# Four graph layers on one core: attention merges three chunks behind, with exponentials in PSUM; in the passes the one-hots are built ahead and the counts alternate with the dense products

### What does this kernel compute?

```python
h = max(layernorm(x), 0); x = x + L0(h)    # edge filter network, messages, sum by source
h = max(layernorm(x), 0); x = x + L1(h)    # graph attention
h = max(layernorm(x), 0); x = x + L2(h)    # sum of neighbours, both degrees, matmul, relu
h = max(layernorm(x), 0); x = x + L3(h)    # two weighted convolutions with prelu

def L1(h):
    z = h @ W
    e = leaky_relu(z[src] @ a_src + z[dst] @ a_dst)
    ex = exp(e - segment_max(e, dst)[dst])
    return segment_sum(ex / segment_sum(ex, dst)[dst] * z[src], dst)
# L2: one pass over the edges (all weights 1); L3: two passes (edge_weight)
#     out = segment_sum(h[src] * weight, dst)
```

### What does the change do?

In attention ScalarE writes both exponentials to PSUM (`weight_ps`, `fade_ps`), so that VectorE's two copies go; the edge weights are copied by ScalarE before the scaling (`degrees_beside`; the scaling covers columns 0 to 128 only and leaves them); the destination score is loaded straight into the pair; the merge stands three chunks behind and ahead of the exponents, and uses the window register that the maxima loaded. In the passes VectorE builds the gathered one-hot one slot earlier and the first two dense one-hots at the end of the slot before; TensorE makes two counts, half of its dense products, the third count, the other half, and then the gathered sums.

```diff
+        weight_ps = psB[:, 200:200 + TILES]
+        fade_ps = [psB[:, (2 + k) * P:(3 + k) * P] for k in range(2)]
 SyncE
+            def load_near_zd(st):
+                if st.s >= 2:
+                    sp.wait_ge(l1["edge"], st.s - 1)
+                    sp.wait_ge(l1["top_diag"], st.s - 1)
+                sp.sem_inc(turns, 1)
+                sp.dma_start(mcol["pair"][st.k][:, 0:2],
+                             tables[1][bass.ds(window(sp, st), P), ZD:ZD + 2]).then_inc(zd_in[st.k], 16)
-                    chunk_by_chunk(sp, [(load_indices(1), 0), (load_zd, 2)], v)
+                    chunk_by_chunk(sp, [(load_indices(1), 0), (load_near_zd, 2)], v)
 ScalarE
+            def near_exps(st):
+                ready(act, l1["decay_arg"], st)
+                ready(act, l1["arg"], st)
+                A.activation(weight_ps, small["b"][st.k][:, :], ACT.Exp).then_inc(l1["ex"], 1)
+                A.activation(fade_ps[st.k], decay[st.k][:, :], ACT.Exp).then_inc(l1["decay"], 1)
+            def degrees_beside(st):
+                rows_ready(act, 1, st)
+                A.copy(tiles(G[st.r][:, :])[:, :, ZD], ew[:, st.cols]).then_inc(l1["scaled_rows"], 1)
-  [(diagonals, 0), (exps, 1), (onehot_turned, 0), (node_sums, 1)]
+  [(diagonals, 0), (degrees_beside, 0), (near_exps, 1), (onehot_turned, 0), (node_sums, 1)]
 TensorE, passes
                     if v < CHUNKS:
-                        dense_counts(v)
+                        dense_counts(v, range(min(m.built, 2)))
+                    if GROUP <= v < CHUNKS + GROUP:
+                        dense_sums(v // GROUP - 1, v % GROUP, 0)
+                    if v < CHUNKS:
+                        dense_counts(v, range(2, m.built))
+                    if GROUP <= v < CHUNKS + GROUP:
+                        dense_sums(v // GROUP - 1, v % GROUP, 1)
                     if LEAD <= v < CHUNKS + LEAD:
                         gathered_sums(v - LEAD)
-                    if GROUP <= v < CHUNKS + GROUP:
-                        dense_sums(v // GROUP - 1, v % GROUP)
                     near_nodes(n, v)
 VectorE, attention (near_maxima, near_exponents as before but for what is shown)
+                def near_maxima(st):
+                    windows[st.c] = at = bass.ds(window(dve, st), P)
...
+                    V.tensor_copy(top_old[:, :], top[:, at]).then_inc(l1["old_row"], 1)
+                    ready(dve, l1["old_row"], st)
+                    V.tensor_tensor_reduce(tmp[4][:, :], top_old[:, :], ident[:, :], 1.0, 0.0, ALU.mult, ALU.add,
+                                           mcol["old"][k][:, 0:1]).then_inc(l1["old_col"], 1)
+                    ready(dve, l1["mx"], st)
+                    V.tensor_tensor(mcol["t"][k][:, 0:1], mcol["mx"][k][:, 0:1], mcol["pair"][k][:, 0:1],
+                                    ALU.add).then_inc(l1["t1"], 1)
...
+                def near_weights(st):
+                    ready(dve, l1["ex"], st)
+                    ready(dve, l1["decay"], st)
+                    ready(dve, l1["scaled_rows"], st)
+                    V.tensor_tensor(tiles(G[st.r][:, :])[:, :, 0:D + 1], tiles(G[st.r][:, :])[:, :, 0:D + 1],
+                                    along(weight_ps, D + 1), ALU.mult).then_inc(l1["weights"], 1)
+                def near_merge(st):
+                    at = windows[st.c]
+                    for b in blocks_at(1, "prod", st.c + 2):
+                        reached(dve, ns["prod"], at_block("prod", 1, b))
+                    done_before(dve, l1["added"], st, 1)
+                    V.tensor_tensor(tmp[0][:, :], acc[:, at], fade_ps[st.k], ALU.mult)
...
-  [(new_maxima, 1), (window_onehot, 0), (exponents, 1), (weights, 1), (merge, 2), (largest, 0)]
+  [(near_maxima, 1), (near_onehot, 0), (near_merge, 3), (near_exponents, 1), (near_weights, 1), (largest, 0)]
 VectorE, passes
+                    for j in range(min(m.built, 2)):
+                        dense_hot(0, j)
                     for v in range(slots_of(n)):
                         if v < CHUNKS:
-                            for j in range(m.built):
+                            for j in range(2, m.built):
                                 dense_hot(v, j)
-                        if LEAD <= v < CHUNKS + LEAD:
-                            thin_onehot(v - LEAD)
+                        if LEAD <= v + 1 < CHUNKS + LEAD:
+                            thin_onehot(v + 1 - LEAD)
...
                             add_gathered(v - LEAD - 1)
+                        if v + 1 < CHUNKS:
+                            for j in range(min(m.built, 2)):
+                                dense_hot(v + 1, j)
```

More of the change, by code:

```diff
@@ L1371, in gathered_sums, with dense_sums @@
                     ins.then_inc(s["sums"], 1)
-                def dense_sums(group, part):
+                def dense_sums(group, part, half_):
                     g = group % 2
-                    if part == 0:
+                    from_, middle, to = (q * BLOCKS // (2 * GROUP) for q in (2 * part, 2 * part + 1, 2 * part + 2))
+                    if part == 0 and half_ == 0:
                         if m.built:
@@ L1384, in dense_sums @@
                             pe.wait_ge(mixed["spread"], m.spread((group - 1) * GROUP))
-                    for h in range(part * BLOCKS // GROUP, (part + 1) * BLOCKS // GROUP):
+                    for h in (range(from_, middle), range(middle, to))[half_]:
                         ins = M.matmul(segments((psC, psF)[g][:, 0:m.dense * SEG], m.dense), block_of(stage, h),
@@ L1388, in dense_sums @@
                                        start=(h == 0), stop=(h == BLOCKS - 1))
-                    if part == GROUP - 1:
+                    if part == GROUP - 1 and half_ == 1:
                         ins.then_inc(mixed["applied"], 1)
@@ new lines, in near_exponents @@
+                def near_exponents(st):
+                    k, at = st.k, windows[st.c]
+                    e = psC[:, 0:2 * TILES].rearrange("p (t o) -> p t o", o=2)
+                    ready(dve, l1["edge"], st)
+                    V.tensor_tensor(small["zde"][k][:, :], tiles(G[st.r][:, :])[:, :, ZS], e[:, :, 0],
+                                    ALU.add).then_inc(l1["zde"], 1)
+                    ready(dve, l1["toprow"], st)
+                    done_before(dve, l1["decay"], st, 2)
+                    V.tensor_tensor(decay[k][:, :], top_old[:, :], psD[:, 0:P], ALU.subtract).then_inc(l1["decay_arg"], 1)
+                    ready(dve, l1["zde"], st)
+                    V.scalar_tensor_tensor(out=small["l"][k][:, :], in0=small["zde"][k][:, :], scalar=SLOPE_GAT,
+                                           in1=small["zde"][k][:, :], op0=ALU.mult, op1=ALU.max).then_inc(l1["leak"], 1)
+                    V.tensor_copy(top[:, at], psD[:, 0:P]).then_inc(l1["top_new"], 1)
+                    ready(dve, l1["leak"], st)
+                    V.tensor_tensor(small["zde"][k][:, :], small["l"][k][:, :], e[:, :, 1],
+                                    ALU.subtract).then_inc(l1["arg0"], 1)
+                    ready(dve, l1["arg0"], st)
+                    V.tensor_scalar(small["b"][k][:, :], small["zde"][k][:, :], 0.0, None, ALU.min).then_inc(l1["arg"], 1)
@@ L2172, in near_pass @@
                             add_gathered(v - LEAD - 1)
+                        if v + 1 < CHUNKS:
+                            for j in range(min(m.built, 2)):
+                                dense_hot(v + 1, j)
                 out_degree_roots()
                 for v in range(slots_of(1)):
-                    chunk_by_chunk(dve, [(new_maxima, 1), (window_onehot, 0), (exponents, 1), (weights, 1), (merge, 2),
-                                         (largest, 0)], v)
+                    chunk_by_chunk(dve, [(near_maxima, 1), (near_onehot, 0), (near_merge, 3), (near_exponents, 1),
+                                         (near_weights, 1), (largest, 0)], v)
                     near_nodes(1, v)
```

30 lines of the change are left out of this document (27 added, 3 removed).

### Where does the old version spend its time?

How to read it: one execution, slowest core, us unless ns; L and a number is a source line. 1 busy time by engine, 2 the same in 40 slices (tenths; PEclk the granted TensorE clock), 3 DMA queues, 4 the chain that set the end, 5 groups by cost and what they waited for, 6 DMA issues and landing times.

```text
span 5344.4 us, 89296 instructions
## 1 busy us (share of the span) xinstructions
PE 4027.9 (75%) x26176; PEld 3581.8 (67%) x26176; DVE 3142.9 (59%) x11560; ACT 1649.0 (31%) x3533; POOL 3676.1 (69%) x3340
## 2 busy tenths in 40 slices
PE   3776767667774477778778777777799888698887
PEld 2655555555553477777777756676688787588886
DVE  3655555555552567777777756666566565355555
ACT  3444444444442333333333333323211111011010
POOL 0788888888887076666666556767677777667776
PEclk9877777777776777777778889999899999799998
DMA  7666666666665322222222222222344444444443
GB/s 211 128 116 116 116 111 113 116 116 114 112 115 69 98 56 52 49 52 52 50 50 52 43 67 53 54 52 55 102 136 141 139 131 149 142 158 159 149 150 110
DMA packets 412959, 541.56 MB, mean 101 GB/s; under 512 B 139471, under 2 KB 324408, under 8 KB 405944
## 3 DMA queue, kind: packets, MB, share of 16 engines
q0 software_dynamic: 199680, 221.72, 24.2%
q1 hardware_dynamic: 178524, 289.13, 17.3%
q10 hardware_dynamic: 34396, 26.36, 1.7%
HBM read 383.80 MB, written 153.13 MB: 100 GB/s over the span
## 4 chain that ended last, share of the span: by engine, by line
PE 38%; DMA 17%; issue 15%; POOL 13%; DVE 12%; DVEq 2%; ACT 1%; SPq 1%; POOLq 0%; ACTq 0%
DMA sums<-G,idx 15%; POOL sums L859 9%; PE psC L1386 8%; PE psF L1386 7%; PE psC L1318 5%; POOL G L835 4%; PE psA L1308 4%; PE psE L1369 4%; PE psD L1369 3%; PE psA L1355 2%; PE psB L1355 2%; DVE S L2129 2%; DVE mc_mx L1793 1%; DVE early L2117 1%; PE psD L1323 1%
## 5 line engine op out<-in xcount | busy, mean ns | idle before, releaser
L835 POOL DMA_INDIRECT G<-table,idx x1664 | 1602.4, 963 | 682.6 <-issue 588.0
L859 POOL DMA_INDIRECT sums<-G,idx x832 | 1283.7, 1543 | 340.7 <-issue 161.5
L816 POOL DMA_INDIRECT G<-table,idx x832 | 786.9, 946 | 410.6 <-issue 272.3
L1090 ACT COPY arena<-psA 128x600 f32<-128x600 f32 x312 | 205.7, 659 | 1157.3 <-PE psA L1355 1145.7
L1258 PE MATMUL psE<-arena,stage 128*128 128x128 f32 x832 | 211.3, 434 | 454.9 <-ACT G L1019 454.8
L1258 PEld LDWEIGHTS psE<-arena,stage 128*128 128x128 f32 x832 | 181.2, 321 | 539.6 <-ACT G L1019 539.6
L1386 PE MATMUL psC<-arena,stage 128*128 128x144 f32 (+1 forms) x3822 | 501.5, 290 | 22.7 <-DMA arena<-adjacency 14.4
L1710 DVE TENSOR_TENSOR arena<-psB,G 128x1024 f32<-128x1024 f32 x104 | 127.3, 1224 | 654.8 <-PE psB L1239 654.7
L1386 PEld LDWEIGHTS psC<-arena,stage 128*128 128x128 f32 x3822 | 488.7, 199 | 25.0 <-issue 24.1
L1386 PE MATMUL psF<-arena,stage 128*128 128x144 f32 (+1 forms) x3822 | 499.4, 289 | 0.0
L1386 PEld LDWEIGHTS psF<-arena,stage 128*128 128x128 f32 x3822 | 487.2, 198 | 0.0
(11 more groups left out here) (296 smaller groups left out, 8194.6 us busy)
## 6 DMA issues: line engine op xcount, KB each, us to landing
adjacency<-arena SPq DMA_DIRECT2D x26, 2400.0 KB
arena<-adjacency SPq DMA_DIRECT2D x26, 2400.0 KB
acc<-in_src_row SPq DMA_DIRECT2D x104, 512.0 KB
arena<-in_dst_row SPq DMA_DIRECT2D x104, 512.0 KB
G<-table,idx POOLq DMA_INDIRECT x2496
sums<-G,idx POOLq DMA_INDIRECT x832
sums<-arena ACTq DMA_DIRECT2D x4, 3300.0 KB, 39.6
table<-cut ACTq DMA_DIRECT2D x147, 64.0 KB
```

The source lines that it names most:

```text
L816: pool.indirect_dma_start(G[st.r][:, t * width:(t + 1) * width], None, tables[n], bass.IndirectOffsetOnAxis(ap=idx[st.r][:, t:t + 1], axis ...
L835: pool.indirect_dma_start(G[at.r][:, t * D:(t + 1) * D], None, tables[n], bass.IndirectOffsetOnAxis(ap=idx[at.r][:, t:t + 1], axis=0)).the ...
L859: pool.indirect_dma_start(sums_dram[t % SUMS], bass.IndirectOffsetOnAxis(ap=idx[st.r][:, t:t + 1], axis=0), G[st.r][:, t * TW:(t + 1) * TW ...
L1090: A.copy(dense_at(at.g, m.loaded + j, at.place), counts_in((c * m.built + j) % 2)).then_inc(mixed["kept"], 1)
```

### How long did it take before?

| | us |
|---|---|
| median of 3 runs (lowest, highest) | 5339.0 (5338.36, 5346.49) |
| the profiled execution | 5346.22 |
| its span, first to last instruction | 5344.4 |
| TensorE busy | 4027.9 (75%) |
| VectorE busy | 3142.9 (59%) |
| ScalarE busy | 1649.0 (31%) |
| GpSimd busy | 3676.1 (69%) |
| mean granted TensorE clock | 0.843 |

### Did it help?

Faster: a run takes 3.6% less time than it did.

The changed kernel takes 5152.7 us (median of 4 runs, 5143.1 to 5155.4); the one before took 5341.0 beside it. The ratio is 0.9643, 95% interval 0.9626 to 0.9660: 188 us less, where the forecast had 122 less, 5217 us, and its range ended at 5160. The direction and the places hold. The profiled execution gained 203 us where the sum had 122; of the 81 us between them 44 lie in attention, 10 in pass 2 and 28 in pieces that the sum had at nothing.

What follows compares the result with a forecast made beforehand. Attention was taken as bound by a loop through engines, pass 2 as above its gather floor, passes 3 and 4 at it. -75 (attention) - 53 (pass 2) + 6 (passes 3, 4) = -122 us, median 5217 us; range 5160 to 5300.

Steps and rivals of the forecast that it cites:

- the loop through the engines: Attention: pair, per-edge products, masked scores, Sign, maximum, pair again was said to set its pace, 11.5 us a chunk.
- its floor: Gather pace of GpSimd, one per 1.25 us: 6.25 us a chunk in pass 2, 10.0 us in attention.
- The place of the merge: Attention: merge moved ahead of the exponents, the maximum starts at the weights' end, 1.33 us earlier a step.
- the exchange of exponentials: Attention: the copy saved set against weights waiting for the second exponential (0.29 us); taken as nothing, between 0.2 lost and gained.
- the order of the small maxima: Attention: three small VectorE operations follow in a chain where two overlapped; 0.18 us lost a step, bounds 0 and 0.4.
- degrees and score column: Attention: degrees' copy on ScalarE hidden, score's DMA into the pair early enough; both nothing, uncovered about 0.2 and up to 2 us.
- the mean over the chunks: Attention: 0.8 us gained a chunk over 94 chunks, 75 us; bounds 28 and 136 us.
- The limit of 0.9: Attention: steps following no node update gain at most 0.9 us, since TensorE idles just 0.92 us before the pair.
- Rival 1: Attention: less idle time keeps the upper clock and attention falls to the gather floor, -136 us; kernel 5156 us; chance 0.13.
- Rival 2: Attention: TensorE waits for the later weights instead, gain only 0.3 us a chunk; kernel 5264 us; chance 0.15.
- two covered waits: Pass 2: TensorE's waits for the gathered one-hot and for ScalarE emptying the counts' bank, 136 us in 100 slots, get covered.
- Rival 4: Passes: VectorE's slot lies between ends of TensorE's slots, chunks pay the excess; total +75 us, 5414 us; chance 0.08.

Runs made afterwards that it cites:

- e8: Kernel before, attention gathering only the first 4 of each chunk's 8 tiles: attention 1183.5 us, kernel 5368.3 us (one run).
- e1: Changed kernel with attention's VectorE, SyncE and ScalarE lists of before, new passes kept: 5296.4 us, ratio 0.9923 to before; pass 2 626.9 us.
- e3: Changed kernel with only the merge put back, two chunks behind and after the weights: attention 1184.7 us, kernel 5285.4 us, ratio 0.9901 to before.
- e5: Kernel before with only the merge moved three chunks behind, ahead of the exponents, saving the window register's load: attention 1053.8 us, ratio 0.9718 to before.
- e4: Kernel before with unused filling matmuls (3, or 13 with a node update) ahead of attention's per-edge products: attention 1126.6 us, ratio 0.9895 to before.
- e12: Changed kernel with 4 of 8 tiles gathered in attention and unused filling matmuls ahead of per-edge products: attention 966.2 us, kernel 5065.3 us (one run).
- e7: Changed kernel with attention gathering only the first 4 of each chunk's 8 tiles: attention 1047.4 us, kernel 5148.0 us (one run).
- e13: Changed kernel with unused filling matmuls ahead of attention's per-edge products, all tiles gathered: attention 1038.2 us, kernel 5130.4 us, ratio 0.9600 to before.
- e9: Changed kernel with TensorE's order of before in the passes, one-hots still built ahead: pass 2 629.3 us, kernel 5164.2 us, ratio 0.9650 to before.
- e10: Changed kernel with VectorE's one-hot order of before in the passes, TensorE's new order kept: pass 2 626.3 us, kernel 5159.7 us, ratio 0.9643 to before.
- e11: Changed kernel with the passes' gathered sums straight behind the first two counts, ahead of the dense products: 5158.4 us, ratio 0.9650 to before.

### Why was the prediction wrong in its size?

- **What bounds before: right.** Halving the gathers left attention at 1183.5 (e8): it was held elsewhere, as the loop through the engines has it. Pass 2 stood 64 us above its floor and gave 62 to 63 of them (after, e1).
- **The place of the merge: right.** e3 and e5 show it from both sides. I priced the edits around it too (the exchange of exponentials 0, the order of the small maxima 0.18 lost, degrees and score column 0); that their sum is small agrees with e3 and e5, but no run shows the single terms. The weights do wait for the second exponential: 66.4 us in 98 steps, 0.68 a step, more than the 0.29 that I had set against the copy.
- **The step that failed** is the mean over the chunks: "0.8 us a chunk ... 94 x 0.8 = 75 us". Measured is 119.4 us: 1.27 over those 94, 1.15 over all 104. I took each step's gain at the clock that the step had, and the shorter wait gave back clock too. In the window 1942 to 2800 a chunk lost 1.40 us. Of these, 0.35 + 0.18 = 0.53 are TensorE's own matmuls getting shorter, a term that the sum did not have; 0.87 is the rest, near my 0.8. By the same shares, 45 of the 119 us are clock and 74 the rest, where I had 75: an estimate, worked out from the groups and not measured by a run that fixes the clock. That filling TensorE's waits shortens its matmuls is borne out by e4 (0.61) and by e12 against e7 (attention from 1047.4 to 966.2). The limit of 0.9 for the steps that follow no node update, set because TensorE idles just 0.92 us there, left out the same term.
- **Rival 1 (the clock) had the time, 5156, but not its limit.** It said that attention would fall to the gather floor. It came within 17 us of it, yet e7 shows that taking half of the gathers away brings only 9 us more: the step of 10.1 us was a limit as near. My evidence against the rival was that TensorE was at its lower level after an idle stretch of only 0.92 us. That row was right for its step. But in after nearly half of the per-edge products start with hardly a wait, and a shift of the clock from 0.79 to 0.83 was enough for some four tenths of the gain; where the wait is gone in nearly all steps, it is 0.93 (e13) and 0.97 (e12). A chance of 0.13 was too low for a mechanism that needed to happen only in part, and the range should have gone to the floors of both stages.
- **Rival 2 (the weights become what TensorE waits for)** didn't come: 5.2 us of such waits in after, 1880 to 2900.
- **Pass 2: right,** -53 forecast, -63 measured: I kept 0.1 us a chunk for node work that does not show. **Its mechanism: incomplete.** I counted two covered waits; e9 and e10 show that either edit alone is enough, and e9 that the wait for ScalarE's copies was not what held the pass.
- **Passes 3 and 4: right.** +6 forecast, +3.5 and +3.3 measured, and e9 and e10 put them on TensorE's order. Rival 4 (lockstep) did not come: the gathers of pass 3 took 759.4 us (before 758.5), those of pass 4 630.3 (before 635.3).
- **Not in the sum at all:** 18 us ahead of attention, 5 behind its last gather, 5 in pass 4. The profiled execution is 9.6 us below the median of after, so part of this is no gain. Of the 5 us in pass 4 some belong to the new order: the kernels with after's passes take 629.3 to 632.0 us there, those with before's 632.4 to 635.3 (e9 to e11, with parts of it, 629.9 to 634.1).

### What carries over to other kernels?

In a list that an engine works off in order, ask of each item what is queued behind it: 1.35 us of work and a wait for TensorE, in front of the one instruction that the loop through all engines needs next, cost about 120 us in 104 steps, while the edits on the instructions themselves brought nothing that shows. When a change shortens TensorE's waits and the granted clock stands well below full (0.79 here), price its matmuls at both levels, since the shorter wait gives back clock too, here some four tenths of what was gained. And a stage that lands at the pace of its gathers is not thereby held by them alone: with half of the gathers it took 1047, with the filling 1038, and only with both 966, so floor and loop were about equally long.

### What did the runs show of the hardware?

Matmuls that compute nothing useful made the kernel faster: 27708 for 26176 in the whole program, 0.4% less time in after and 1.05% less in before. In e13 per-edge products of 16 matmuls take 1.86 us on average; at the upper level the timelines have 1.95 for them in before and 1.84 to 1.95 in after, 1.84 in steps without a wait ahead of them. The granted clock in e13's attention is 0.93 (0.97 in e12, where the step is shorter still). In e4 an idle time of 0.7 us a chunk was left ahead of them (56.9 us in 78 chunks), and the masked scores, next in line, still took 2.92 us; with 1.5 and 2.1 us of it in the whole window of 858 us (e12, e13) they took 2.17 and 2.37. ScalarE writes its exponentials to PSUM in 0.18 and 0.26 us, where the earlier trace rows has 0.29 for the second into SBUF (0.21 for the first in the same step); the Trainium skill, ScalarE: Activation LUTs, section "Step-by-step: what each stage is for", calls PSUM the quicker destination, and these 0.03 us agree with it, though no run shows a gain from them.
